# Narrow attention of a four-layer network: scores in tiles of 32 rows, mixing turned round, scores one step sooner, and a weight split moved to GpSimd

**Trace summary.** How to read it: one execution, slowest core, us unless ns; L and a number is a source line. 1 busy time by engine, 2 the same in 40 slices (tenths; PEclk the granted TensorE clock), 3 DMA queues, 4 the chain that set the end, 5 groups by cost and what they waited for, 6 DMA issues and landing times. The chain is left out here.

```text
span 930.2 us, 20849 instructions
## 1 busy us (share of the span) xinstructions
PE 796.8 (86%) x6004; PEld 663.0 (71%) x6004; DVE 655.0 (70%) x1581; ACT 526.0 (57%) x1188; POOL 529.8 (57%) x762
## 2 busy tenths in 40 slices
PE   1589899874769999389999999999999999849997
PEld 1456776654748788257888888888888888747886
DVE  5488888844756767257787878877787887526884
ACT  2467677734547976135565555555655655416664
POOL 6478998833027688255555655655555554205664
PEclk9989999975559999679999999999999999989999
DMA  3711111007602333210111111011111110001221
GB/s 106 195 44 55 41 40 34 29 15 281 264 29 86 102 105 97 70 56 18 44 38 43 42 39 32 31 37 42 40 39 42 38 34 19 6 24 57 74 73 51
DMA packets 59294, 58.46 MB, mean 63 GB/s; under 512 B 14458, under 2 KB 55806, under 8 KB 58466
## 3 DMA queue, kind: packets, MB, share of 16 engines
q1 hardware_dynamic: 55826, 48.42, 16.3%
q0 software_dynamic: 3408, 9.31, 3.5%
HBM read 42.11 MB, written 15.60 MB: 62 GB/s over the span
## 5 line engine op out<-in xcount | busy, mean ns | idle before, releaser
L1952 POOL TENSOR_TENSOR w_rnorm<-w_ssq,minus_half 128x4 f32<-128x4 f32 x128 | 129.3, 1021 | 17.2 <-DVE w_ssq L1853 15.6
L1945 POOL TENSOR_TENSOR w_pn<-w_probs,w_rsums 128x256 f32<-128x256 f32 x64 | 39.3, 614 | 169.6 <-DVE w_rsums L1861 169.6
L1772 PE MATMUL w_o_ps<-w_weights,e_weights 128*128 128x256 f32 x768 | 107.8, 290 | 1.4 <-DVE e_weights L1877 1.4
L1723 PE MATMUL w_q_ps<-w_weights,w_xnt 128*128 128x512 f32 x384 | 103.4, 405 | 0.1
L1853 DVE TENSOR_REDUCE w_ssq<-w_squares 128x4 f32<-128x516 f32 x128 | 87.7, 688 | 19.2 <-ACT w_squares L1800 16.8
L1772 PEld LDWEIGHTS w_o_ps<-w_weights,e_weights 128*128 128x128 f32 x768 | 96.3, 191 | 1.7 <-DVE e_weights L1877 1.7
L1821 ACT CAST e_weights<-w_y_ps 128x512 fp32r<-128x512 f32 x64 | 37.7, 589 | 89.8 <-PE w_y_ps L1761 89.7
L1723 PEld LDWEIGHTS w_q_ps<-w_weights,w_xnt 128*128 128x128 f32 x384 | 72.6, 192 | 21.3 <-DVE w_qn L1869 4.1
L1877 DVE TENSOR_TENSOR e_weights<-w_y_ps,e_weights 128x512 fp32r<-128x512 f32 x64 | 44.1, 689 | 38.1 <-ACT e_weights L1821 37.6
L1716 PE MATMUL w_k_ps<-w_weights,w_cts 128*128 128x512 f32 x192 | 63.0, 437 | 4.4 <-DVE w_kn L1869 3.3
L666 POOL TENSOR_TENSOR n_kb<-n_kt,n_mask 128x512 f32<-128x512 f32 x64 | 64.9, 1043 | 2.8 <-ACT n_kt L512 2.8
(11 more groups left out here) (266 smaller groups left out, 2125.9 us busy)
## 6 DMA issues: line engine op xcount, KB each, us to landing
rows_scratch<-e_yb SPq DMA_DIRECT2D x39, 128.0 KB
n_xt<-in_x_dram SPq DMA_DIRECT2D x16, 128.0 KB, 2.3
n_xres<-in_x_dram SPq DMA_DIRECT2D x16, 128.0 KB, 2.1
x_scratch<-n_xres SPq DMA_DIRECT2D x16, 128.0 KB, 1.7
w_weights_raw<-in_w_wo_dram SPq DMA_DIRECT2D x1, 2048.0 KB, 13.4
w_weights_raw<-in_w_wq_dram SPq DMA_DIRECT2D x1, 2048.0 KB, 13.4
normed_scratch<-ternary SPq DMA_DIRECT2D x4, 512.0 KB, 12.7
w_xt<-x_scratch SPq DMA_DIRECT2D x16, 128.0 KB, 2.1
```

What stands on the lines that cost most here:

```text
L1723: mm = pe.matmul(q_ps[:], xnt[:, a, k, :], wq[:, b, k, cols], start=(a + b + k == 0), stop=(b == 1 and k == DK - 1))
L1772: mm = pe.matmul(o_ps[:, 0:DIM], y[:, a, h, :], w.product(b, q * QUAD + h), start=(q + h + a + b == 0), stop=(q == NQ - 1 and h == QUAD - ...
L1952: pool.tensor_tensor(rnorm[:, i, :], ssq[:, i, :], minus_half[:].to_broadcast([P, QUAD]), ALU.pow).then_inc(rnorm_made, 1)
```

**Timings so far.**

| | before |
|---|---|
| time, median of 3 | 933.64 us |
| profiled execution | 932.02 us, span 930.2 us |
| busy PE / weight load | 796.8 us (86%) / 663.0 us (71%) |
| busy DVE / ACT / POOL | 655.0 (70%) / 526.0 (57%) / 529.8 us (57%) |
| 60 to 150 us: one step of the narrow attention | 9.87 us (score product at 90.45 us, the next at 100.32 us) |
| granted TensorE clock from 60 to 180 us | 1.00 of full speed |

**Reference program.**

```python
def reference(x, ctx_1024, ...):
    x = x + _L0_xattn_ref(_layernorm(x), ctx_1024, ...)     # narrow attention: the change acts here
    x = x + _L0_ffn_ref(_layernorm(x), ...)                 # 8 experts, top 2
    x = x + _L1_xattn_ref(_layernorm(x), ctx_1024, ...)     # wide attention, 16 heads of 128
    x = x + _L1_ffn_ref(_layernorm(x), ...)                 # ternary feed-forward
    return x

def _L0_xattn_ref(x, y, ...):       # HD = 16, H = 16, EPS = 1e-6
    def _ln(t, w, b):
        m = jnp.mean(t, axis=-1, keepdims=True)
        v = jnp.var(t, axis=-1, keepdims=True)
        return (t - m) * jax.lax.rsqrt(v + EPS) * w + b
    def _attn(q, k, v):
        s = jnp.einsum('bhqd,bhkd->bhqk', q, k) * SCALE
        return jnp.einsum('bhqk,bhkd->bhqd', jax.nn.softmax(s, axis=-1), v)
    q = _ln((x @ Wq + bq).reshape(b, s1, H, HD), qn_w, qn_b)
    k, v = _ln(y_main @ Wk + bk, kn_w, kn_b), y_main @ Wv + bv               # 48 rows
    k_dca, v_dca = _ln(kv_dca[:, :, 0], kn_dca_w, kn_dca_b), kv_dca[:, :, 1] # 16 rows
    ctx = _attn(q, k, v) + _attn(q, k_dca, v_dca)
    return ctx @ Wo + bo
```

**Change tried.** The scores no longer use spread keys over 128 rows. Each product takes 32 rows (two heads), multiplies 64 queries with 128 columns (two heads times 64 keys), and goes to one of four PSUM banks, one for each group of 32 rows. ACT writes the keys twice, once with the gains of the other head set to zero, from a small table `key_norms` that DVE makes once; POOL's spreading and the tile `kt` go. The mix has values as the stationary operand (32 columns) and turned probabilities as the moving one (64 columns), so its result is already turned: the copy `copy_mixed` and the turn `turn_cx` go. Maxima and shift take all 16 heads in one instruction per kind of key, two instead of four. Scores, softmax, mix and output come one step sooner. `qkn` gets two buffers. POOL does both parts of the weight split. The order of stages changes on every engine. Declarations of semaphores and other repeated names are left out below.

```diff
     PAIRS = HEADS // 2
+    ROWS = P // (2 * HD)
...
         mask = sb("mask", [P, HC])
+        side = sb("side", [P, 2])
+        key_norms = sb("key_norms", [P, 2, 4])
...
         rnorm = sb("rnorm", [P, 2 * HEADS])
-        qkn = sb("qkn", [P, 2 * HEADS, HD])
+        qkn = sb("qkn", [P, 2, 2 * HEADS, HD])
         qt = sb("qt", [P, 2, NC, P])
-        kt = sb("kt", [P, NC, P])
-        kb = sb("kb", [P, 2, NC, 2, HC, SEQ])
+        kb = sb("kb", [P, 2, NC, 2, P])
...
 
         qk_ps = bank("qk_ps", [P, 2 * QDIM])
-        v_ps = bank("v_ps", [P, 512])
+        vx_ps = bank("vx_ps", [P, 512])
         t_ps = bank("t_ps", [P, 512])
-        qkt_ps = bank("qkt_ps", [P, 2, NC, P])
-        s_ps = [bank(f"s_ps{c}", [P, HC, SEQ]) for c in range(NC)]
-        pt_ps = bank("pt_ps", [P, PAIRS // NC, P])
-        cx_ps = bank("cx_ps", [P, PAIRS, 2, 2 * HD])
+        turn_ps = bank("turn_ps", [P, 2 * NC, P])
+        s_ps = bank("s_ps", [P, ROWS, 512])
+        s_view = s_ps[:, :, 0:2 * NC * SEQ].rearrange("p r (g k) -> p r g k", k=SEQ)
...
                 dve.wait_ge(const_in, 16 * N_CONST)
+                dve.tensor_reduce(side[:], mask[:].rearrange("p (g s) -> p s g", s=2), X, ALU.add).then_inc(hsum_made, 1)
+                dve.wait_ge(hsum_made, 5)
+                dve.tensor_tensor(key_norms[:], norms[:, None, 2:6].to_broadcast([P, 2, 4]),
+                                  side[:, :, None].to_broadcast([P, 2, 4]), ALU.mult).then_inc(centre_made, 1)
...
 
-                pipeline(sp, TILES, PER, [(0, load), (8, store), (4, load_res), (0, load_next)], LEAD)
+                pipeline(sp, TILES, PER, [(0, load), (7, store), (4, load_res), (0, load_next)], LEAD)
...
                 def scores(u):
                     pe.wait_ge(qt_made, u.n + 1)
                     pe.wait_ge(kb_made, (u.n + 1) * 4)
+                    wait(pe, shift_made, u.n * 2)
                     for c in range(NC):
-                        wait(pe, shift_made, (u.n - 1) * 4 + 2 * c + 2)
                         for b in range(2):
                             half = slice(b * SEQ, (b + 1) * SEQ)
-                            mm = pe.matmul(s_ps[c][half].rearrange("p h k -> p (h k)"), qt[:, u.m % 2, c, half],
-                                           kb[:, u.m % 2, c, b].rearrange("p h k -> p (h k)"), start=True, stop=True)
-                        mm.then_inc(s_made, 1)
+                            for r in range(ROWS):
+                                rows = slice(32 * r, 32 * (r + 1))
+                                mm = pe.matmul(s_ps[half, r, c * P:(c + 1) * P].rearrange("p (s k) -> p s k", s=2),
+                                               qt[rows, u.m % 2, c, half], kb[rows, u.m % 2, c, :, half],
+                                               start=True, stop=True)
+                    mm.then_inc(s_made, 1)
...
                     pe.wait_ge(cts_lo, (u.n + 1) * 2)
-                    for out, first, ready in ((qk_ps[:, QDIM:], 0, k_made), (v_ps[:, 0:QDIM], QDIM, v_made)):
...
 
                 def turn_qk(u):
                     pe.wait_ge(qkn_made, u.n + 1)
-                    wait(pe, kt_out, u.n * 2)
                     wait(pe, qt_made, u.n)
+                    wait(pe, kb_made, u.n * 4)
+                    wait(pe, pt_out, (u.n - 1) * NC)
                     for i in range(2 * NC):
-                        mm = pe.transpose(qkt_ps[:, i // NC, i % NC, :],
-                                          qkn[:, i * HC:(i + 1) * HC, :].rearrange("p h d -> p (h d)"), ident[:])
+                        mm = pe.transpose(turn_ps[:, i, :],
+                                          qkn[:, u.m % 2, i * HC:(i + 1) * HC, :].rearrange("p h d -> p (h d)"), ident[:])
                     mm.then_inc(qkt_made, 1)
 
                 def turn_probs(c):
                     def turn(u):
                         pe.wait_ge(pn_made, (u.n + 1) * 2)
                         wait(pe, pt_out, u.n * NC + c)
-                        for i in range(PAIRS // NC):
-                            hp = c * (PAIRS // NC) + i
-                            mm = pe.transpose(pt_ps[:, i, :], pn[:, 2 * hp:2 * hp + 2, :].rearrange("p h k -> p (h k)"),
+                        if c == 0:
+                            pe.wait_ge(qt_made, done_by(u.n + 2))
+                            pe.wait_ge(kb_made, done_by(u.n + 2) * 4)
+                        for r in range(ROWS):
+                            first = (r * NC + c) * 2
+                            mm = pe.transpose(turn_ps[:, r, :], pn[:, first:first + 2, :].rearrange("p h k -> p (h k)"),
                                               ident[:])
                         mm.then_inc(pt_made, 1)
                     return turn
 
                 def mix(u):
                     pe.wait_ge(vb_made, (u.n + 1) * 4)
-                    wait(pe, cx_out, u.n * 2)
-                    for hp in range(PAIRS):
-                        if hp % (PAIRS // NC) == 0:
-                            pe.wait_ge(pt_out, u.n * NC + hp // (PAIRS // NC) + 1)
-                        mm = pe.matmul(cx_ps[:, hp], pt[:, hp, :], vb[:, u.m, hp].rearrange("p b c d -> p (b c d)"),
-                                       start=True, stop=True)
-                    mm.then_inc(cx_made, 1)
-
-                def turn_cx(u):
-                    pe.wait_ge(cx_out, (u.n + 1) * 2)
                     wait(pe, res_made, u.n)
-                    pe.wait_ge(xnt_lo, done_by(u.n + 6))
-                    for k in range(DK):
-                        mm = pe.transpose(t_ps[:, 256 + k * P:256 + (k + 1) * P], cx[:, k * P:(k + 1) * P], ident[:])
+                    for c in range(NC):
+                        pe.wait_ge(pt_out, u.n * NC + c + 1)
+                        for b in range(2):
+                            half = slice(b * SEQ, (b + 1) * SEQ)
+                            for r in range(ROWS):
+                                mm = pe.matmul(t_ps[32 * r:32 * (r + 1), 256 + c * P + b * SEQ:256 + c * P + (b + 1) * SEQ],
+                                               vb[:, u.m, c * ROWS + r, b].rearrange("p c d -> p (c d)"),
+                                               pt[:, c * ROWS + r, half], start=True, stop=True)
                     mm.then_inc(cxt_made, 1)
...
                 def turn_x(u):
                     pe.wait_ge(xn_made, u.n + 1)
                     wait(pe, xnt_lo, u.n)
-                    wait(pe, res_made, u.n - 5)
+                    wait(pe, vb_made, u.n * 4)
                     for k in range(DK):
-                        mm = pe.transpose(t_ps[:, k * P:(k + 1) * P], xn[:, k * P:(k + 1) * P], ident[:])
+                        mm = pe.transpose(vx_ps[:, 256 + k * P:256 + (k + 1) * P], xn[:, k * P:(k + 1) * P], ident[:])
                     mm.then_inc(xnt_made, 1)
 
-                pipeline(pe, TILES, PER, [(5, scores), (7, turn_cx), (2, project), (6, turn_probs(0)), (7, output),
-                                          (6, turn_probs(1)), (3, turn_qk), (6, mix), (1, turn_x)], LEAD)
+                pipeline(pe, TILES, PER, [(2, project), (4, scores), (5, turn_probs(0)), (6, output), (1, turn_x),
+                                          (5, turn_probs(1)), (3, turn_qk), (5, mix)], LEAD)
 
             @block.scalar
             def _(act):
                 def exps(u):
-                    act.wait_ge(shift_made, (u.n + 1) * 4)
+                    act.wait_ge(shift_made, (u.n + 1) * 2)
                     wait(act, pn_made, u.n * 2)
                     act.activation(probs[:], shifted[:], ACT.Exp, scale=SCALE).then_inc(exp_made, 1)
 
...
 
                 def spread_values(u):
                     act.wait_ge(v_made, u.n + 1)
-                    wait(act, cx_made, u.n - PER + 1)
+                    wait(act, cxt_made, u.n - PER + 1)
                     for b in range(2):
                         for par in range(2):
-                            src = v_ps[b * SEQ:(b + 1) * SEQ, 0:QDIM].rearrange("p (a c d) -> p a c d", a=PAIRS, c=2)[:, :, par, :]
+                            src = vx_ps[b * SEQ:(b + 1) * SEQ, 0:QDIM].rearrange("p (a c d) -> p a c d", a=PAIRS, c=2)[:, :, par, :]
                             act.copy(vb[par * SEQ:(par + 1) * SEQ, u.m, :, b, par, :], src).then_inc(vb_made, 1)
 
                 def copy_qk(u):
                     act.wait_ge(qkt_made, u.n + 1)
-                    wait(act, s_made, (u.n - 1) * NC)
-                    act.activation(qt[:, u.m % 2], qkt_ps[:, 0], ACT.Identity, bias=norms[:, 1:2],
+                    wait(act, s_made, u.n - 1)
+                    act.activation(qt[:, u.m % 2], turn_ps[:, 0:NC], ACT.Identity, bias=norms[:, 1:2],
                                    scale=norms[:, 0:1]).then_inc(qt_made, 1)
-                    wait(act, kb_made, u.n * 4)
-                    for kind in range(2):
-                        src = qkt_ps[:, 1].rearrange("p c n -> p (c n)")
```

(119 more changed lines are left out.)

**Estimate beforehand.** It took a step bounded at about 9.0 us by the loop through the one bank of projected queries and keys, with PE's order ending there too; 11 us from steps plus 7 us of drain gave 916 us, range 900 to 930.

**Effect.** Run time went down by 2.5%.

The changed kernel takes 910.61 us, the median of 4 runs (908.53 to 914.48), against 934.3 us before beside it (4 runs). The ratio is 0.9746, with a 95% interval of 0.9702 to 0.979. The profiled execution took 914.48 us, span 912.7 us, the longest of the four.

A forecast was written before the change was run, and what follows sets the result against it.

The forecast's parts named there:

- the sum of 18 us: Whole kernel: 11 us from about 13 full steps plus some 7 us from one drain step gone, 18 us less.
- the narrow products: TensorE, narrow attention: scores about 1.7 us and mix 1.2 us, against 1.9 and 1.9 before, from 38 ns per product.
- GpSimd's 4.05 us of key spreading: GpSimd, narrow attention step: loses the spread keys, 4.05 us, and takes the weight split, estimated at 2.2 us.
- The feared other side: TensorE: small matmuls cost 119 ns each, 64 take 7.6 us, step grows 2.7 us, kernel about 965 us; chance of slower 0.09.
- the 7 us of drain: End of the narrow attention: one step of the drain is gone, some 7 us measured by the last steps of before.
- The loop that I worked out at 9.0 us: Narrow attention, single projected query/key bank: project, square, sum, maxima and shift, root, normalise; about 9.0 us, where PE's order also ends.
- 1.4 us for what VectorE loses: VectorE, narrow attention step: loses its half of the split and two maxima and shift instructions, some 1.4 us.
- 13 full steps at 0.85 us: Narrow attention: the shorter step saves 0.85 us on about 13 full steps, 11 us.

**Why the prediction was right, and where its steps were off.**

The prediction was 916 us in a range of 900 to 930; the kernel takes 910.61. The gain has the forecast side and place, but the sum of 18 us was built on a step of 9.0 us where 8.47 was measured, and two of its errors cancel: the narrow products were taken too dear, and the loop too cheap at that price. That the total came so close is in part luck.

**The main cause.** Before, a step was a loop between TensorE, ScalarE and VectorE: on TensorE projection, turned (transposed) probabilities and output product; then on VectorE the residual, the row sums, the softmax sums, the normalising; then the next projection. VectorE was busy 74.79 of 90 us, stood idle 15.1 us in two waits per step, and the step took 10.03 us on average. After, it is busy 85.19 of 90 us and the step is 8.47 us. Scaled to a step, its busy time fell only from 8.33 to 8.02 us, but its idle time from 1.70 to 0.45 us: 1.25 of the 1.56 us are waits that are gone.

The smaller of the two waits, 5.8 us in 9 steps, was the residual's, for the output product. It is gone because VectorE now does row sums, maxima and shift while TensorE does that product, and because the narrow scores are ready in time for them. With the residual stage alone put back ahead of the row sums the kernel took 950.41 us, longer than before the change; the steps of that run that kept the full clock took 10.3 to 11.0 us. The larger wait, 9.3 us in 9 steps, was for the high half of the normalised input, which ScalarE made only after it had copied the mixed values out. The change takes that copy away, turns the input ahead of the mix and lets VectorE take the low half later; which of these three ends the wait was not tested one by one, but the moved loads do not, as with them alone it stayed at 10.0 us. The new order was not run in the kernel before by itself, so its share of the gain is shown only by what its loss costs.

**Moved loads.** I took GpSimd's 4.05 us of key spreading for one of the limits. It was none by itself: with most of it left out of the kernel before, the time stayed at 930.26 us against 931.95. With the weight split put on GpSimd as well, and no other part of the change, the kernel before took 923.98 us against 933.43, so 9.4 us less (seven eighths of the spreading were left out there, and not done by ScalarE as in the changed kernel). In the changed kernel the split put back costs some 17 us (927.35 us). The two numbers don't add with the others, as each removed part leaves another limit, and in several runs the clock was lower too.

**The narrow products** were the term that I sized worst: 1.7 us for the scores and 1.2 for the mix, worked out from 38 ns per small product in the wide attention. Measured were 0.69 and 0.65 us for 32 each, about 20 ns apiece. In the kernel before 8 products moved 4,096 columns in 1.94 us, 2.1 columns per ns; the same number of columns over four groups of 32 rows took 0.69 us, 5.9 per ns. The Trainium skill, TensorE: Matmul & The Clock Gate, Packing small matmuls, says that products in different row groups of the array run concurrently; the trace agrees, with 2.8 times the rate. With these products issued three times (1.65 and 1.55 us) the kernel took 928.57 us and VectorE waited for the scores again, so their cheapness was needed for the gain. It is not a gain by itself: with score columns and mixing products left out of the kernel before, and nothing else changed, it took 954.04 us against 931.95, at a granted clock of 0.80. The feared other side, 119 ns per small product, did not come; its 965 us come to 962 with the 13 steps and the 7 us of drain of my own sum.

**The loop that I worked out at 9.0 us** let VectorE wait for the scores behind the projection and TensorE end at the same time. With scores of 0.69 us neither holds: VectorE's own sum is the limit. With the maxima cut to 8 keys, 0.8 us less of VectorE's work, the kernel took 900.0 us. The loop was also sized too low for the prices that I took: with products of 1.65 and 1.55 us, near my 1.7 and 1.2, the step was 9.80 us and not 9.0. And I took 1.4 us for what VectorE loses, while its busy time per step fell by 0.31. The low part of the split went, and the joined maxima and shift take 1.27 us each for 1.40 and 1.38; against that the normalised input grew from 0.41 to 0.90 us on average, and the small operations that need each other's results now follow each other directly, where others stood between them before.

**The count.** 13 full steps at 0.85 us and 7 us of drain (the last tiles leaving the pipeline) were 11 steps at 1.4 us and 4.3 us; the errors partly cancel. The Trainium skill, Perfetto Trace Analysis, Identifying the Most-Contended Engine, says to optimise the engine with the highest occupancy first, and to judge TensorE by its weight loads. Before, those took 64.26 of 90 us, and of the other engines GpSimd was the fullest with 80.92; relieving it alone changed nothing, so here the measurement goes against the rule. By its busy time TensorE was the fullest (81.71), and relieving it alone lost 22 us.

**What to carry to other kernels.**

When several engines in a software pipeline are each 80 to 90% busy, write down the loop that closes over the one buffer that is not doubled, and count the waits in it: the stage order on the engine in that loop can be worth more than any load (here one stage's place about 40 us, and both moved loads 9.4 us in the kernel before). Put the stage that waits for the longest chain of another engine last, and fill the time before it with work that is ready. Relieve an engine only when something can use the time: here two such runs gave nothing and a loss.

**What the runs showed of the hardware that was not expected.**

- TensorE's clock: with waits of 0.61 us ahead of the projection and about 0.7 us ahead of a turn, the granted clock was 1.00 from 60 to 150 us (2.4 GHz). After a wait of 1.65 us ahead of the projection (the weight split back on ScalarE and VectorE) and of 2.04 us (score columns and mixing products left out of the kernel before) it was 0.51 and 0.50 over the projection (1.2 GHz), whose first six products took 1.50 and 1.62 us where 0.93 to 0.98 stood before. The length of that wait does not decide it. The kernel before had waits of up to 1.4 us there and kept 1.00, and with the residual stage back ahead of the row sums the six products took 0.97 us behind a wait of 1.62 us and 1.65 us behind one of 0.88 us. What makes the clock fall stays open. Where score columns and mixing products were left out of the kernel before, the kernel was 22 us slower, at a granted clock of 0.80 from 60 to 150 us.
- VectorE and GpSimd hold each other up: the low part of the split took 0.78 us, and 1.67 us while GpSimd did products of 128x512; the last Newton step, 128x32, took 0.19 us in the changed kernel and 1.17 us beside GpSimd's scaling of the probabilities; the normalised input took 0.92 us beside it for 0.41. That operation began 0.12, 0.71 and 1.19 us behind the start of GpSimd's scaling in three steps of the changed kernel and took 1.51, 0.92 and 0.44 us, so each time it ended 1.63 us behind that start. The Trainium skill, SBUF — State Buffer, two separate sides, has a port pair that GpSimd and some kinds of VectorE instruction take in turn, each for a whole instruction; the trace agrees.
